# A fused eight-layer sequence kernel: setup constants and first input reordered around the first convolution

## The edit

SyncE loads `cols`, then chunk 0's input, then `const`, then the other inputs, and last `rows`, `lat` and `stage`; its wait for `setup_done` ahead of the inputs is gone. ScalarE computes the sigmoid ahead of its transfer issues. VectorE doesn't wait for the sigmoid any more before the reciprocal; the constants for dynamics and routing, and the six values computed beside the reciprocal, go into a function that runs as a step of its own, after the first chunk's convolution and ahead of its statistics. GpSimd's wait for the slot buffers moves to its first scatter.

```diff
--- before.py
+++ after.py
@@ -85,14 +85,14 @@ (table MERGE, entry DVE: one more 0 near its start, everything behind it moved on by one place)
@@ -1243,16 +1243,9 @@
             step(V.scalar_tensor_tensor(cc(C_T1_), col("ph_im"), col("ph_im"), cc(C_T0), ALU.mult, ALU.add))
             V.memset(cc(C_E), 2.718281828459045)
             V.tensor_copy(cc(C_T0), cc(C_T1_)).then_inc(setup_done, 1)
-            dve.wait_ge(setup_act, 1)
             dve.wait_ge(setup_pow, 3)
             step(V.reciprocal(cc(C_RM), cc(C_MAG)))
             V.tensor_scalar(cc(C_UR), col("ph_re"), cc(C_RM), None, ALU.mult)
-            V.tensor_scalar(cc(C_OMSW), cc(C_SW), -0.5, 0.5, ALU.mult, ALU.add)
-            V.tensor_scalar(cc(C_NSW), cc(C_SW), -0.5, None, ALU.mult)
-            V.tensor_scalar(cc(C_HSW), cc(C_SW), 0.5, None, ALU.mult)
-            V.tensor_scalar(cc(C_HB2), col("ha_b2"), 0.5, None, ALU.mult)
-            V.tensor_scalar(sc[:, C_HSH:C_HSH + 3], part("cols", "sh_b2"), 0.5, None, ALU.mult)
-            V.tensor_tensor(cc(C_RB2), col("iw"), col("ref_b2"), ALU.mult)
             step(V.tensor_scalar(cc(C_UI), col("ph_im"), cc(C_RM), None, ALU.mult))
             V.tensor_tensor(cc(C_T0), cc(C_UI), col("lc_im"), ALU.mult)
             V.tensor_tensor(cc(C_T1_), cc(C_UI), col("lc_re"), ALU.mult)
@@ -1278,19 +1271,29 @@
             V.scalar_tensor_tensor(inject[:, 0, :], cos, col("pi_re"), tmp[:, 0:256], ALU.mult, ALU.add)
             step(V.scalar_tensor_tensor(inject[:, 1, :], cos, col("pi_im"), tmp[:, 256:512],
                                         ALU.mult, ALU.subtract))
-            dve.wait_ge(landed["const"], 16)
-            dve.wait_ge(landed["rows"], 16)
-            V.tensor_scalar(sc[:, C_BQM:C_BQM + 4], part("const", "head_rows"), col("bq"), None, ALU.mult)
-            dve.wait_ge(landed["stage"], 16)
-            V.tensor_copy(slot_b[:], w["stage"])
-            cen = part("rows", "centroid")
-            step(V.tensor_tensor(sc[:, C_SQ:C_SQ + E8], cen, cen, ALU.mult))
-            V.tensor_scalar(tri[:], part("const", "causal")[:, 0:128], -1.0, None, ALU.is_ge)
-            V.tensor_copy(iota[:, 0:8], part("const", "iota"))
-            V.tensor_scalar(iota[:, 8:16], part("const", "iota"), 8.0, None, ALU.add)
-            V.memset(iota[:, 20:21], 0.0)
-            V.tensor_scalar(iota[:, 16:20], part("const", "iota")[:, 0:4], 128.0, None, ALU.mult)
             V.memset(cc(C_T0), 0.0).then_inc(setup_done, 1)
+
+            def constants():
+
+                dve.wait_ge(setup_act, 1)
+                V.tensor_scalar(cc(C_OMSW), cc(C_SW), -0.5, 0.5, ALU.mult, ALU.add)
+                V.tensor_scalar(cc(C_NSW), cc(C_SW), -0.5, None, ALU.mult)
+                V.tensor_scalar(cc(C_HSW), cc(C_SW), 0.5, None, ALU.mult)
+                V.tensor_scalar(cc(C_HB2), col("ha_b2"), 0.5, None, ALU.mult)
+                V.tensor_scalar(sc[:, C_HSH:C_HSH + 3], part("cols", "sh_b2"), 0.5, None, ALU.mult)
+                V.tensor_tensor(cc(C_RB2), col("iw"), col("ref_b2"), ALU.mult)
+                dve.wait_ge(landed["const"], 16)
+                dve.wait_ge(landed["rows"], 16)
+                V.tensor_scalar(sc[:, C_BQM:C_BQM + 4], part("const", "head_rows"), col("bq"), None, ALU.mult)
+                dve.wait_ge(landed["stage"], 16)
+                V.tensor_copy(slot_b[:], w["stage"])
+                cen = part("rows", "centroid")
+                V.tensor_tensor(sc[:, C_SQ:C_SQ + E8], cen, cen, ALU.mult)
+                V.tensor_scalar(tri[:], part("const", "causal")[:, 0:128], -1.0, None, ALU.is_ge)
+                V.tensor_copy(iota[:, 0:8], part("const", "iota"))
+                V.tensor_scalar(iota[:, 8:16], part("const", "iota"), 8.0, None, ALU.add)
+                V.memset(iota[:, 20:21], 0.0)
+                step(V.tensor_scalar(iota[:, 16:20], part("const", "iota")[:, 0:4], 128.0, None, ALU.mult))
 
             def statistics(k, n, src):
 
@@ -1571,6 +1574,9 @@
                         dve.wait_ge(X.conv_pool.s, X.conv_pool.at(k, "cos"))
                         V.tensor_tensor(z, z, gr, ALU.add).then_inc(X.conv.s, 1)
                         yield
+                        if (k, "A") == TURNS["att"][0]:
+                            constants()
+                            yield
                     if i == 6:
                         dve.wait_ge(T.filled, T.full(k, "A", "z"))
                         statistics(k, "a", lambda t: T.bank(k, "A", "z")[:, t * 128:(t + 1) * 128])
@@ -2065,6 +2071,8 @@
 
             bias_at = sum(list(W_DYN.values())[:list(W_DYN).index("ex_b2")])
             bias_end = bias_at + W_DYN["ex_b2"]
+            act.wait_ge(setup_done, 1)
+            A.activation(cc(C_SW), col("sw"), ACT.Sigmoid).then_inc(setup_act, 1)
             act.dma_start(w["att1"][:], packs["att1"]).then_inc(landed["att1"], 16)
             for n in range(2):
                 act.dma_start(x_slots[n], x_in.rearrange("g d b t -> (g d b t)")[0:(1 + SLOTS) * D].rearrange(
@@ -2080,8 +2088,6 @@
                 act.dma_start(part("dyn", "ex_b2")[32 * r:32 * r + 32, :],
                               packs["dyn"][0:32, bias_at:bias_end]).then_inc(landed["dyn"], 16)
             act.dma_start(w["att3"][:], packs["att3"]).then_inc(landed["att3"], 16)
-            act.wait_ge(setup_done, 1)
-            A.activation(cc(C_SW), col("sw"), ACT.Sigmoid).then_inc(setup_act, 1)
             act.wait_ge(setup_done, 2)
 
             loaded = [None]
@@ -2501,7 +2507,6 @@
             G.tensor_tensor(sc[:, C_R:C_R + 1], sc[:, C_E:C_E + 1], sc[:, C_NEG:C_NEG + 1],
                             ALU.pow).then_inc(setup_pow, 1)
             pool.wait_ge(setup_done, 2)
-            pool.wait_ge(slots_set, 32 + 16 * STREAMS)
             count = [0]
 
             def step(ins):
@@ -2568,6 +2573,8 @@
                 if n >= 2:
                     for g in (GROUPS - 2, GROUPS - 1):
                         pool.wait_ge(*group_landing(x_landed, *MIXES[n - 2], g))
+                if n == 0:
+                    pool.wait_ge(slots_set, 32 + 16 * STREAMS)
                 pool.wait_ge(T.placed.s, T.placed.at(k, st, "pos"))
                 for i in range(2 * TILES):
                     G.indirect_dma_start(x_slots[n % 2][:], bass.IndirectOffsetOnAxis(ap=pos[:, s, i:i + 1], axis=0),
@@ -2791,11 +2798,16 @@
             def no_steps(k):
                 yield from ()
 
-            for name in ("cols", "stage", "const", "rows", "lat"):
-                sp.dma_start(w[name] if name == "stage" else w[name][:], packs[name]).then_inc(landed[name], 16)
-            sp.wait_ge(setup_done, 1)
-            for k in CHUNK_IDS:
+            def weights_of(*names):
+                for name in names:
+                    sp.dma_start(w[name] if name == "stage" else w[name][:], packs[name]).then_inc(landed[name], 16)
+
+            weights_of("cols")
+            input_of(0)
+            weights_of("const")
+            for k in CHUNK_IDS[1:]:
                 input_of(k)
+            weights_of("rows", "lat", "stage")
             sp.dma_start(w_b2[:], packs["ffn3"][0:E8, sum(W_FFN3.values()) - 128:]).then_inc(landed["b2"], 16)
             stages = {st: mixture(st) if st in MIX else no_steps for st in STAGES}
             interleave(stages, MERGE["SP"])
```

More of the change, by code:

```diff
@@ L87 @@
     DVE=(
[L88 to L95, removed]
+        "0000000011100101010012222212000201303331310010031020003200222321311111110011101313001030300000102200"
+        "2220022211000012002200002002220033033111131111132120332330113303030110003001111111111111100102222322"
+        "2202032311221111122001222202112222222221120010000000000000000100120022003333022233333131020331222330"
+        "0000000003333003333333322030003300000011111112001000000011001100110111100001101100000011223133333313"
+        "1223321111110022021111112222331221112222222223321222111112232020020000010111111111111031003111100130"
+        "0111111333333303330222222222222333332333222022222233331101002222222222222332322222222222303111100233"
+        "3333333333111113113333133331311010011002102313333033330101033331012202120332222222202032033133322131"
+        "2321332111023312132211211333323333333313131323223322320223323232322322121031333333323233233333333"
     ),
```

## The program it belongs to

```python
x = _layernorm(x + _L0_attn_ref(x, phazor, phazor_init, last_conv_re, last_conv_im))  # complex long convolution
x = _layernorm(x + _L0_ffn_ref(x, ...))    # 8 experts, 2 per token
x = _layernorm(x + _L1_attn_ref(x, ...))   # attention with rope
x = _layernorm(x + _L1_ffn_ref(x, ...))    # latent attention, then 8 experts and a shared one
x = _layernorm(x + _L2_attn_ref(x, ...))   # attention in a window of 32
x = _layernorm(x + _L2_ffn_ref(x, ...))    # gated dynamics, two iterations, 8 experts
x = _layernorm(x + _L3_attn_ref(x, ...))   # look back over 32 tokens
x = _layernorm(x + _L3_ffn_ref(x, ...))    # 8 experts by distance to a centroid

# the first sublayer
mag = jnp.abs(ph)
ph = ph / mag * jnp.exp(-mag)
prog = ph[None, :] ** t
filt = prog * ph_init[None, :]
conv = ifft(fft(filt) * fft(x))[:, :L, :]
out = (conv + last_conv * prog * ph).real

# in the dynamics
sw = jax.nn.sigmoid(shared_weight)
x_next = sw * x_sh + (1.0 - sw) * x_r
```

## Where the time went without the edit

| | before |
|---|---|
| median of 3 runs | 1167.35 us |
| lowest, highest | 1162.75, 1169.45 us |
| profiled execution: its time | 1169.51 us |
| profiled execution: span | 1167.6 us |
| mean granted TensorE clock | 0.907 |
| busy: TensorE matmul | 920.9 us (79%) |
| busy: VectorE | 727.3 us (62%) |
| busy: ScalarE | 609.0 us (52%) |
| busy: GpSimd | 403.2 us (35%) |

### One profiled run, no edit

How to read it: one execution, slowest core, us unless ns; L and a number is a source line. 1 busy time by engine, 2 the same in 40 slices (tenths; PEclk the granted TensorE clock), 3 DMA queues, 4 the chain that set the end, 5 groups by cost and what they waited for, 6 DMA issues and landing times.

```text
span 1167.6 us, 19159 instructions
## 1 busy us (share of the span) xinstructions
PE 920.9 (79%) x5985; PEld 647.5 (55%) x5996; DVE 727.3 (62%) x2359; ACT 609.0 (52%) x1168; POOL 403.2 (35%) x443
## 2 busy tenths in 40 slices
PE   0277577986768878999958989999999987897881
PEld 0167557784546744555625644444446656687781
DVE  6685255473554776468648677975686766685442
ACT  0024255575337636788558645756567744644240
POOL 1435354345573553324333221430202203405413
PEclk9997779998978888899979999999999999988786
DMA  8146456553314102200132000000023435547771
GB/s 302 54 144 211 145 164 184 156 147 110 90 60 122 40 19 82 61 19 8 42 95 71 22 19 1 1 1 1 22 92 95 129 103 151 150 131 233 213 225 42
DMA packets 134515, 115.48 MB, mean 99 GB/s; under 512 B 11400, under 2 KB 130192, under 8 KB 134128
## 3 DMA queue, kind: packets, MB, share of 16 engines
q1 hardware_dynamic: 124704, 95.24, 27.7%
q0 software_dynamic: 6144, 12.60, 3.5%
q10 hardware_dynamic: 3568, 6.43, 1.5%
HBM read 95.08 MB, written 21.11 MB: 100 GB/s over the span
## 4 chain that ended last, share of the span: by engine, by line
PE 53%; ACT 14%; DVE 12%; issue 6%; another core or an unknown queue 6%; POOL 5%; DMA 2%; ACTq 1%; SPq 1%; POOLq 0%; DVEq 0%
PE bank L979 10%; PE bank L655 10%; PE bank L1002 5%; PE bank L701 5%; PE bank L597 5%; ACT L2092 4%; PE bank L740 2%; PE bank L604 2%; ACT att L2181 2%; PE bank L670 1%; PE bank L586 1%; PE bank L969 1%; POOL nx L2586 1%; ACT hid L2130 1%
## 5 line engine op out<-in xcount | busy, mean ns | idle before, releaser
L655 PE MATMUL bank<-xt_group,w_gu 128*128 128x128 f32 (+1 forms) x1440 | 210.6, 294 | 17.7 <-ACT hid L2130 6.1
L655 PEld LDWEIGHTS bank<-xt_group,w_gu 128*128 128x128 f32 (+1 forms) x1440 | 189.9, 200 | 33.5 <-issue 14.4
L2092 ACT ACT_TABLE_LOAD x134 | 171.9, 1283 | 38.0 <-PE bank L1002 17.2
L979 PE MATMUL bank<-picked,w_dyn 128*128 128x512 f32 x320 | 147.4, 611 | 0.7 <-DVE picked L1854 0.7
L701 PE MATMUL bank<-w_dn,hid 128*128 128x128 f32 (+1 forms) x720 | 112.8, 292 | 18.8 <-issue 7.4
L2535 POOL TENSOR_SCALAR rstd<-mv 128x4 f32<-128x4 f32 x32 | 6.6, 206 | 319.8 <-DVE mv L1302 319.1
L701 PEld LDWEIGHTS bank<-w_dn,hid 128*128 128x128 f32 (+1 forms) x720 | 98.4, 204 | 29.8 <-issue 14.4
L979 PEld LDWEIGHTS bank<-picked,w_dyn 128*128 128x128 f32 x320 | 60.4, 196 | 77.4 <-issue 75.7
L2653 POOL TENSOR_TENSOR att<-att,lsm 128x512 f32<-128x512 f32 x64 | 67.4, 1068 | 88.0 <-DVE lsm L1719 63.9
L2573 POOL DMA_INDIRECT x_slots<-x,pos x64 | 63.0, 985 | 100.0 <-DVE pos L1442 83.2
L2130 ACT ACTIVATE hid<-bank,early 114x128 f32<-114x128 f32 x180 | 52.7, 366 | 65.5 <-PE bank L655 38.6
(11 more groups left out here) (342 smaller groups left out, 1853.8 us busy)
## 6 DMA issues: line engine op xcount, KB each, us to landing
w_gu<-in_ffn SPq DMA_DIRECT2D x60, 342.0 KB
w_gu<-in_ffn SPq DMA_DIRECT2D x60, 256.0 KB
x_group<-x_slots SPq DMA_DIRECT2D x60, 192.0 KB
y_slots<-early SPq DMA_DIRECT2D x60, 192.0 KB
w_dn<-in_ffn SPq DMA_DIRECT2D x60, 192.0 KB
w_dn<-in_ffn SPq DMA_DIRECT2D x60, 128.0 KB
w_gu<-in_ffn SPq DMA_DIRECT2D x60, 128.0 KB
w_dn<-in_ffn SPq DMA_DIRECT2D x60, 64.0 KB
```

The source lines that it names most:

```text
L655: last = nc.tensor.matmul(bk[0:rows, o:o + 128], w_gate_up(k, st, j, half, f), xt_group[:, group_slot(k, st, g), c:c + 128], start=True, s ...
L979: last = nc.tensor.matmul(bk[:], part("dyn", "ex_w2")[:, h * 384 + at:h * 384 + at + 128], picked[:, 2 * h + t - 1, :], start=False, stop= ...
L2092: A.preload_act_table_set(name)
```

## A guess before measuring

One serial chain through VectorE's filter and first convolution was taken as the bound; 6.7 us won at the convolution less 0.6 us lost gave 6.1 us, so 1161.3 us, range 1156 to 1167.5 us.

## Timing with the edit

The edit saved 0.58% of the run time.

The kernel after takes 1159.64 us (median of 10 runs, 1155.2 to 1164.89) beside 1167.38 us for the kernel before (median of 10 runs, 1161.31 to 1170.28). The ratio is 0.9942, 95% interval 0.9915 to 0.9968: faster by 0.58%, 6.8 us (3.7 to 9.9 us). Zero lies outside the interval; half a per cent, the border that the forecast named, lies inside it, so on which side of the border the gain falls isn't settled. The profiled execution took 1159.38 us, with a span of 1157.4 us; the busy times of the engines are those of before within 1 us, TensorE at 920.3 us. No engine has less work; what changed is how long they wait.

The account below looks back on a forecast made before the run.

Parts of the forecast that it names:

- the border that the forecast named: Whole kernel: 0.52% less predicted, right on the border of half a per cent; chance of faster by over 0.5% 0.48.
- The wait: VectorE's setup: without waiting for ScalarE's sigmoid the reciprocal starts at about 6.2 us instead of 11.21, 5.0 us earlier.
- The start of the first convolution: VectorE's first convolution starts at about 16.1 us instead of 22.78, 6.7 us earlier.
- The constants' way back: Between first convolution and statistics: moved operations (1.7 us, about 0.2 us waiting) partly fill VectorE's 1.27 us wait; 0.6 us lost.
- The stage pack: SyncE's last load: starts while ScalarE's queue is quiet, wanted at about 23.4 us, there with a few us to spare.
- ScalarE's transfers start later: ScalarE's queue: its transfers start some 5 us later and are wanted only after the first convolution.
- The new order of loads: SyncE's queue: inputs took 19.7 us to land behind the constants; input 0, now second, should land well before 16 us.
- Nearly all reaches the end: Behind the first convolution: routing, scatter and expert stage follow only in sequence, so nearly all of 6.1 us reaches the end.
- The way to a slower kernel that had been named: Stage pack needs twice 19.7 us, VectorE stands until 45 us, 22 us lost against 6, about 1183 us; slower: chance 0.06.

Follow-up runs that it names:

- the kernel with the delay: The kernel after with 34 further memsets of a 128x512 tile on VectorE ahead of the first convolution; median 1181.24 us, ratio 1.0147 to the kernel before.

## Looking back

### Why the prediction was right

The main cause of the gain is that VectorE no longer stands until 11.21 us for a sigmoid that nothing in the filter needs. The sigmoid moved alone brought the statistics of the first convolution from 31.30 to 26.34 us, a lead of 4.96 us, and was measured 3.0 us (0.2 to 5.9) and in a second set 5.8 us (3.2 to 8.3) faster. The whole change, with statistics at 26.21 and 24.92 us in two traces, measured 6.8 us (3.7 to 9.9) and 7.2 us (4.9 to 9.7) faster, where 6.1 us had been forecast. So the rest of the change, the moved constants, the new order of loads and GpSimd's later wait, added only 0.1 to 1.4 us at the front.

The time alone would prove little: the range that was given, 1156 to 1167.5 us, also held a kernel that gains nothing. The steps can be checked one by one.

- The wait, forecast at 5.0 us: right. The reciprocal started at 6.18 us instead of 11.21, just behind GpSimd's last power, which ended at 6.15 us. Of the time that was taken away 1.28 us were the load of the sigmoid's table, from 9.68 to 10.96 us, behind ScalarE's transfer issues; in the kernel after it runs at 0.73 us, in ScalarE's own wait. The wait also goes if ScalarE is left as it was and VectorE merely doesn't ask for the sigmoid: with VectorE's and GpSimd's part of the change alone the reciprocal started at 6.18 us as well, and the kernel was 4.9 us (1.6 to 8.2) faster.
- The start of the first convolution, forecast at 16.1 us: right, 16.05 and 16.07 us in two traces.
- The constants' way back, forecast at 0.6 us: the size was off in one trace. There the lead fell from 6.73 us at the convolution to 5.09 us at the statistics, a loss of 1.64 us, of which 1.21 us are a wait for the stage pack; in the other trace the pack was in time and the loss was 0.33 us (6.71 less 6.38).
- The stage pack, issued "while ScalarE's queue is still quiet" and there "with a few us to spare": the first half was wrong and the second held in one trace of two. ScalarE's first transfer was issued at 4.62 us, a us ahead of the stage pack at 5.64. The pack landed 19.4 us after its issue in one trace, 1.2 us after VectorE wanted it, and 13.9 us after it in the other, some 4 us before. So the forecast of 6.1 us, which lies between the measured leads of 5.1 and 6.4 us, had a term that was luck: nothing in it told which of the two would come.
- That ScalarE's transfers start later (3.9 us measured, 5 forecast) was taken as harmless; in fact the new order of loads needs it. With the sigmoid put back behind ScalarE's transfer issues its bulk of weights starts at 0.73 instead of 4.62 us, const takes 12.9 instead of 5.8 us to land, VectorE waits 2.40 us for rows and 2.04 us for stage, the statistics start at 29.55 us, and the kernel is no faster than before (ratio 0.9995, 0.9971 to 1.0020). In the old program the sigmoid's place matters by the wait for it, in the new one by what it holds back. The page "DMA: Bandwidth & Descriptors" of the Trainium skill (Queues, rings and completion order) says that SyncE and ScalarE each own a ring on each of the same 16 engines, and that an engine takes turns between the rings that have work. By that rule ScalarE's early bulk takes turns from SyncE's loads, and the trace agrees (12.9 beside 5.8 us for const).
- The new order of loads was given a part in the argument ("input 0 should be there well before 16 us"). It is worth little: with the old order and all else of the change, input 0 held the convolution for only 1.23 us, to 17.38 us, and the wait for the stage pack was gone, so that the statistics started at 26.24 and 25.91 us, beside 26.21 and 24.92 us with the new order. The 19.7 us to landing, from which late inputs were feared, are a median over four inputs; input 0, the first of them, landed about 12.8 us after its issue at 4.60 us, also where ScalarE's bulk started at once.
- "Nearly all reaches the end": right as far as the intervals tell. With the statistics 16.0 us later than before the kernel took 17.1 us (11.5 to 22.6) more, and a version with a lead of 7.9 us (constants split over two waits, memsets later, stage loaded earlier) was 11.1 us (6.6 to 15.5) and 7.9 us (4.5 to 11.2) faster. One measurement lies off: the change with the old loads, 5.1 us ahead at the front, measured 9.3 us (6.3 to 12.4), but 4.1 us (1.5 to 6.7) when repeated.
- The way to a slower kernel that had been named, a stage pack that takes twice 19.7 us, did not happen; the pack's latest landing in these traces was 20.7 us after its issue, in the kernel with the sigmoid put back.

Not settled: the profiled spans differ by 10.2 us (1167.6 and 1157.4), more than the lead at the front and more than the timings say. 4.0 us of it lie in one stretch near the end, 29.7 us long in the kernel before and 25.7 us in the kernel after, and about 4 us between 143 and 335 us, of which a second trace of the kernel after showed 1.1 us. In the late stretch thirteen traces show a lower granted clock (0.88 or 0.89) just where ScalarE's sigmoid stands behind its transfer issues, and 0.94 or 1.00 elsewhere. So a small part of the gain may come from there; no run shows it. It isn't the main part, since VectorE's and GpSimd's part alone kept the lower clock there and still was 4.9 us (1.6 to 8.2) faster.

### What to carry to other kernels

Before a chain is shortened by arithmetic, look in it for an operation that waits for a value it doesn't use: one semaphore wait placed too early was here worth 5 us, and moving either the wait or its producer took it away. Part of what it waited for was a table load that the other engine could do while it had nothing else to do. Work that needn't stand in the chain goes best into waits that are there anyway (1.27 us for TensorE, 1.49 us for GpSimd), and a load moved to the end of a queue has to be checked against when its reader now wants it, in more than one trace. Where two queues compete, when the second one starts is a setting of its own: here the new order of loads was worth at most 1.3 us with ScalarE's bulk held back to 4.6 us, and cost 3.3 us without that. And a gain of half a per cent is better shown by the first instruction that moves, read to 0.1 us, than by the total, whose interval here was 6 us wide.

### What the runs showed of the hardware that was not expected

The same transfer in the same program landed 19.4 us after its issue in one trace and 13.9 us in another (stage, 512 KB, behind 2821 KB of other loads in its queue: 39, 4 x 256, 1274, 268 and 216 KB), and the four inputs took 10.3 us (median) in one and 5.9 us in the other, while VectorE's operations up to the first wait for a load agree to some hundredths of a us. In the kernel with the delay, whose loads are the same, the numbers were 19.1 and 10.0 us. Whether the chip or the single execution makes the difference wasn't tested.

The other surprise is how much a stretch late in the kernel varies: the same work, 166 matmul records, took 25.7 us at a granted clock of 1.00 in the kernel after and 29.7 us at 0.89 in the kernel before, with TensorE busy 22.42 and 23.42 us of it, so 3 of the 4 us are waiting. In the second trace of the kernel before it was the other way round: 28.8 us at 0.88, busy 25.23 us, so 2.8 of the 3.1 us are busy time. Windows of the kernel before, one ahead of that stretch and four inside it (window, us, TensorE busy with count, granted clock, share of the DMA engines, GB/s):

```profile
940.00:950.00 10.00, 10.00 (x51) 0.83 0.26 74
...
975.00:980.00 5.00, 5.00 (x48) 1.00 0.68 178
980.00:985.00 5.00, 4.05 (x38) 1.00 0.96 296
985.00:990.00 5.00, 1.37 (x12) 0.84 0.85 280
990.00:1000.00 10.00, 8.29 (x36) 0.74 0.33 91
```

Inside the stretch the clock stands at its upper level (2.4 GHz) in the first two windows, then TensorE is busy only 1.37 us of five, and in that window and the next the mean falls to 0.84 and 0.74, so part of them ran at the lower level (1.2 GHz). But TensorE was busy all of the ten us from 940 us on, at a mean of 0.83. The kernel after, at the same work, had its emptiest such window at 2.58 us busy and kept 1.00:

```profile
980.00:985.00 5.00, 2.58 (x14) 1.00 0.56 167
```
